# The node sum of a graph layer: eight wide fp32r products, or sixteen small fp32 products in column groups

### Which function is being tuned?

```python
def reference(x, adj, ...):
    x = _layernorm(x + _L0_gnn_ref(x, adj, adj, Wq, Wk, Wv, Wo))   # attention, 16 heads
    return _layernorm(x + _L1_gnn_ref(x, adj, router_w, router_b, expert_w, bn_gamma, bn_beta))

def _L1_gnn_ref(x, adj, ...):
    scores = x.mean(axis=1) @ router_w + router_b        # the node sum
    top1 = jnp.argmax(scores, axis=-1)
    support = jnp.einsum('bnh,bhk->bnk', x, expert_w[top1])
    out = jnp.einsum('bnm,bmk->bnk', adj, support)
    ...                                                  # batch norm per expert, relu
```

### What does the change do?

The sum reads x1 as it is, in fp32, in sixteen products of 128 columns that go to four column groups of one bank, at step (8,0) behind the products with V. The lower parts of x1 are made one step later, in (8,1) and (8,2), and wait for the sum. The router's weights are loaded once. The chunks' costs and slots are set anew.

```diff
+SUM_AT = (8, 0)
-COST = {"sum-": 0.7, "route-": 0.1}
-HALF_SLOTS = [4, 4] * 2 + [3, 3] * 4 + [4, 0] + [3, 3] + [2, 1.5] + [3.3, 3.3] * 7
+COST = {"sum-": 0.0, "route-": 0.1}
+HALF_SLOTS = [4, 4] * 2 + [3, 3] * 4 + [4, 0] + [3, 3] + [1.5, 0.9] + [3.2, 3.2] * 7
...
-            elif name == "sum-":
-                wait(eng, dve_lo["X"], b, NT, c + 1 - NT)
-                for part in (x1t, x1_lo_home(b)):
-                    mm = eng.matmul(bank[:, :], ones_r[:, :].to_broadcast([P, P]), part[:, c, :],
-                                    start=(c == 0 and part is x1t), stop=(c == NT - 1 and part is not x1t))
...
+        def pe_sum(eng, b, kind, kind_before):
+
+            bank = bank_at(b, ("sum-", 0))
+            wait_bank(eng, b, ("sum-", 0), kind, kind_before)
+            eng.wait_ge(pool_const, CONSTS)
+            wait(eng, dve_x1, b, NT, 0)
+            parts = [x1_home(b)[:, t, :] for t in range(NT)]
+            for part in parts:
+                for c in range(DT):
+                    mm = eng.matmul(bank[c * HD:(c + 1) * HD, 0:P], ones[:, :].to_broadcast([P, HD]),
+                                    part[:, c * P:(c + 1) * P], start=(part is parts[0]), stop=(part is parts[-1]),
+                                    tile_position=(0, c * HD))
+            mm.then_inc(pe["sum"], 1)
...
                 if closes:
                     pe_pv(eng, b, u // 2 - 1)
+                if (u, j) == SUM_AT and has_prev and attends:
+                    pe_sum(eng, b, kind, kind_before)
...
-                wait(eng, ld_rw, b, 16, 0)
-                eng.tensor_tensor_reduce(out=bank[0:E, :], in0=bank[0:E, :], in1=stage[0:E, 0, :], scale=1.0 / N, scalar=0.0,
+                eng.wait_ge(ld_rw, 16 * DT)
+                eng.tensor_tensor_reduce(out=bank[:, 0:P], in0=bank[:, 0:P], in1=router[:, :], scale=1.0 / N, scalar=0.0,
                                          op0=ALU.mult, op1=ALU.add, accum_out=score).then_inc(dve_mean, 1)
...
-                if u == 8 and j in (0, 1) and has_prev:
-                    if j == 0:
+                first = 1 if attends else 0
+                if u == 8 and j - first in (0, 1) and has_prev:
+                    if j == first:
                         wait(eng, act_hi["X"], b, NT, 0)
                         if b < B:
+                            wait(eng, pe["sum"], b, 1, 0)
                             wait(eng, st_x1, b, 16, 0)
                         else:
                             wait(eng, pe["pv"], b, PAIRS, 0)
-                    for t in (2 * j, 2 * j + 1):
+                    for t in (2 * (j - first), 2 * (j - first) + 1):
                         dve_low(eng, x1_lo_home(b)[:, t, :], x1_home(b)[:, t, :], x1t[:, t, :]).then_inc(dve_lo["X"], 1)
```

More of the change, by code:

```diff
@@ L126, in build_gnn_layers @@
         small = sb("small", [P, 64])
-        ones_r = sb("ones_r", [P, 1], F32R)
+        router = sb("router", [P, P])
+        home_row = sb("home_row", [P, E])
         eps_c = small[:, 1:2]
+        ones = small[:, 2:3]
         rb, iota4 = small[:, 4:8], small[:, 8:12]
         ln_std, ln_rstd = small[:, 24:28], small[:, 28:32]
-        score = small[0:E, 20:21]
+        score = small[:, 20:21]
         ln_var, ln_half = small[:, 12:16], small[:, 16:20]
@@ L203, in dram @@
             return ap[bass.ds(b + off, 1)].rearrange(f"a d1 {rest} -> (a d1) {rest}")
+        CONSTS = 10 + E
         def present(name, has_prev, has_next, attends):
@@ L299, in pe_chunk @@
             bank = bank_at(b, task)
+            if name == "sum-":
+                if c == 0 and b == B:
+                    pe_sum(eng, b, kind, kind_before)
+                return
             if c == 0 and b == B and name == "O-":
@@ L340, in pe_chunk @@
                     wait(eng, dve_mean, b, 1, 0)
-                    mm = eng.matmul(bank[:, 0:E], score.to_broadcast([E, P]), ident[0:E, 0:E], start=True, stop=True)
+                    mm = eng.matmul(bank[:, 0:E], score.to_broadcast([P, P]), home_row[:, :], start=True, stop=True)
                     mm.then_inc(pe["route"], 1)
@@ L345, in pe_chunk @@
                     wait(eng, pool_at, b, NT, 0)
+                if i == 0:
+                    wait(eng, dve_lo["X"], b, NT, c + 1 - NT)
                 mm = three_pass(eng, bank[:, :], lambda h: (x1t, x1_lo_home(b))[h][:, c, i * P:(i + 1) * P],
@@ L838, in sp_slot @@
                 wait(eng, dve_xt, b, DT, DT)
-                wait(eng, dve_mean, b, 1, -1)
                 eng.dma_start(stage[:, :, :], dram(adjT, b, -1).rearrange("(t p) n -> p t n", p=P))\
@@ L871, in sp_slot @@
                 stack(eng, b, 1, 3)
-            if u == 0 and not attends:
-                wait(eng, pool_at, b, NT, 0)
-                eng.dma_start(stage[0:E, 0, :], router_w).then_inc(ld_rw, 16)
             if u == 7 and has_prev and attends:
@@ L877, in sp_slot @@
                 eng.dma_start(dram(x1_dram, b, -1).rearrange("t p n -> p t n"), x1[:, :, :]).then_inc(st_x1, 16)
[L878 to L881, removed]
             if u == 7 and has_next:
@@ L952, in sp_last @@
             if u == 10:
-                wait(eng, dve_mean, b, 1, 0)
                 wait(eng, pool_at, b, NT, 0)
@@ L981, in sp_tail @@
             if u == 11:
-                wait(eng, dve_mean, b, 1, 0)
+                wait(eng, pool_at, b, NT, 0)
                 fetch_x1(eng, 12)
@@ L1065, in _ @@
             sp.dma_start(stage[:, :, :], xT[1].rearrange("(t p) n -> p t n", p=P)).then_inc(ld_xt, 16)
+            sp.wait_ge(pool_const, CONSTS)
+            for c in range(DT):
+                sp.dma_start(router[c * HD:c * HD + E, :], router_w[:, c * P:(c + 1) * P]).then_inc(ld_rw, 16)
             sp.wait_ge(dve_split, 6)
@@ L1098, in _ @@
             pool.memset(ident[:, :], 0.0).then_inc(pool_const, 1)
-            pool.memset(ones_r[:, :].bitcast(F32), 1.0).then_inc(pool_const, 1)
+            pool.memset(ones[:, :], 1.0).then_inc(pool_const, 1)
             pool.memset(eps_c[:, :], EPS).then_inc(pool_const, 1)
@@ L1105, in _ @@
                                pattern=[[-1, P]], channel_multiplier=1).then_inc(pool_const, 1)
+            pool.memset(router[:, :], 0.0).then_inc(pool_const, 1)
+            pool.memset(home_row[:, :], 0.0).then_inc(pool_const, 1)
+            for c in range(DT):
+                pool.wait_ge(pool_const, 6 + E + c)
+                pool.affine_select(out=home_row[:, :], in_=home_row[:, :], compare_op=ALU.not_equal, fill=1.0,
+                                   base=-c * HD, pattern=[[-1, E]], channel_multiplier=1).then_inc(pool_const, 1)
             graphs(pool, pool_slot)
@@ L1309 @@
     ]
-    nc = bacc.Bacc("TRN2", target_bir_lowering=False, num_devices=1, dynamic_dma_scratch_size=1024)
+    nc = bacc.Bacc("TRN2", target_bir_lowering=False, num_devices=1, dynamic_dma_scratch_size=512)
     arrays, args = {}, []
```

### Where does the old version spend its time?

One profiled execution on the slowest core, in us unless ns is written; L12 is line 12 of the kernel. 1 busy time (PEld: TensorE's weight loads), 2 busy tenths in 40 slices (PEclk: granted clock), 3 DMA queues, 4 the chain that ended last, 5 costly groups with the idle time before them and its releaser, 6 DMA issues.

```text
span 2373.7 us, 48551 instructions
## 1 busy us (share of the span) xinstructions
PE 2191.6 (92%) x14496; PEld 1704.6 (72%) x14496; DVE 1677.4 (71%) x4296; ACT 1638.1 (69%) x3876; POOL 1747.5 (74%) x3196
## 2 busy tenths in 40 slices
PE   5789999999999999999999999999999999998864
PEld 3557677777777777777777777777777777776653
DVE  4676868677676867767685867767686776867568
ACT  3676777676676767677676767767676766767357
POOL 3778878787777878777787878777787877777224
PEclk8889999999999999999999999999999999999987
DMA  5897574756657484665657475665747566564877
GB/s 178 270 289 222 156 228 135 252 150 185 192 159 222 140 259 133 201 189 178 194 151 244 139 234 157 193 195 154 227 141 254 140 186 197 175 198 143 319 279 288
DMA packets 212900, 471.60 MB, mean 199 GB/s; under 512 B 40800, under 2 KB 48992, under 8 KB 205856
## 3 DMA queue, kind: packets, MB, share of 16 engines
q1 hardware_dynamic: 211872, 467.45, 63.9%
q10 hardware_dynamic: 768, 1.05, 0.2%
HBM read 269.11 MB, written 65.01 MB: 141 GB/s over the span
## 4 chain that ended last, share of the span: by engine, by line
PE 69%; POOL 10%; DVE 9%; issue 4%; SPq 3%; DMA 2%; ACT 2%; ACTq 0%; POOLq 0%; DVEq 0%
PE t_bank L392 14%; PE p_bank L292 12%; PE p_bank L293 12%; PE p_bank L294 12%; PE o_bank L411 9%; PE s_bank L370 7%; POOL fold L785 5%; POOL fold L787 3%; POOL fold L792 2%; SPq L816 2%; DVE xt L645 1%; DMA qk_w<-qk_split 1%; DVE att L591 1%; PE o_bank L402 1%; DVE sup L645 0%
## 5 line engine op out<-in xcount | busy, mean ns | idle before, releaser
L785 POOL TENSOR_TENSOR fold<-att 128x256 f32<-128x256 f32 x1024 | 766.2, 748 | 348.0 <-DVE nmax L591 248.8
L591 DVE CUSTOM_DVE_ANT_0 att<-s_bank,adj_t 128x512 f32<-128x512 f32 x1024 | 693.7, 683 | 362.2 <-PE s_bank L370 361.6
L485 ACT ACTIVATE att<-att,nmax 128x512 f32<-128x512 f32 x1024 | 738.5, 722 | 165.3 <-POOL fold L785 158.8
L551 ACT ACTIVATE pt<-t_bank 128x512 f32<-128x512 f32 x832 | 490.6, 596 | 367.6 <-PE o_bank L411 252.5
L392 PEld LDWEIGHTS t_bank<-ident,att 128*128 128x128 f32 x4096 | 503.4, 142 | 192.4 <-issue 66.7
L392 PE MATMUL t_bank<-ident,att 128*128 128x128 f32 x4096 | 630.4, 277 | 11.7 <-ACT pt L551 7.0
L787 POOL TENSOR_TENSOR fold<-fold 128x128 f32<-128x128 f32 x1024 | 501.3, 490 | 80.3
L370 PE MATMUL s_bank<-k_stack,q_stack 128*128 128x512 f32 x1024 | 498.0, 487 | 62.7 <-DVE nmax L591 51.5
L792 POOL TENSOR_TENSOR fold<-fold 128x64 f32<-128x64 f32 x1024 | 356.5, 348 | 80.2
L370 PEld LDWEIGHTS s_bank<-k_stack,q_stack 128*128 128x128 f32 x1024 | 197.9, 193 | 82.0 <-DVE nmax L591 57.5
L411 PE MATMUL o_bank<-pt,v 128*32 128x256 f32 x4096 | 248.0, 383 | 3.6 <-issue 2.7
(11 more groups left out here) (371 smaller groups left out, 3689.8 us busy)
## 6 DMA issues: line engine op xcount, KB each, us to landing
q_stack<-qk_t SPq DMA_DIRECT2D x1024, 64.0 KB, 3.5
k_stack<-qk_t SPq DMA_DIRECT2D x1008, 64.0 KB, 2.0
qk_w<-qk_split SPq DMA_DIRECT2D x121, 512.0 KB, 5.3
slot_a<-expert_split SPq DMA_DIRECT2D x16, 2048.0 KB, 8.0
slot_b<-vo_split SPq DMA_DIRECT2D x15, 2048.0 KB, 7.8
slot_a<-vo_split SPq DMA_DIRECT2D x15, 2048.0 KB, 9.5
stage<-in_xT SPq DMA_DIRECT2D x16, 1024.0 KB, 5.7
adj_t<-in_adj SPq DMA_DIRECT2D x64, 256.0 KB, 7.9
```

Of the source, the lines that this page charges most:

```text
L485: eng.activation(att[:, u % 4, j, :], att[:, u % 4, j, :], ACT.Exp, bias=nmax[:, u % 4, j:j + 1], scale=-1.0, accum_out=rsum[:, u % 4, j:j ...
L551: eng.activation(pt[:, j, :, (u % 2) * P:(u % 2 + 1) * P], t_bank[r % 2][:, :].rearrange("p (m n) -> p m n", m=NT), ACT.Copy).then_inc(act ...
L591: eng.tensor_tensor_reduce(out=att[:, u % 4, j, :], in0=s_bank[r % 2][:, :], in1=adj_t[:, t, :], scale=-2.0, scalar=3.0e38, op0=ALU.add, o ...
L785: eng.tensor_tensor(fold1[:, :], a[:, 0:256], a[:, 256:512], ALU.add).then_inc(pool_fold1, 1)
```

### How long did it take before?

| | before |
|---|---|
| median of 3 runs | 2375.19 us (2374.22 to 2376.87) |
| span of the profiled execution | 2373.7 us |
| TensorE (PE) busy | 2191.6 us, 92% |
| VectorE (DVE) busy | 1677.4 us, 71% |
| ScalarE (ACT) busy | 1638.1 us, 69% |
| GpSimd (POOL) busy | 1747.5 us, 74% |
| TensorE's share of the chain that ended last | 69% |
| products with V, 128 groups (L411) | 248.0 us busy |
| TensorE's waits for the logits (L591) before scores | 51.5 us in 52 waits |

### What was predicted before the run?

TensorE was taken to set the pace in the body, with VectorE close behind around the node sum. From 2375 us, 14 us lost over 15 graphs and 3 us gained at the end gave 2386, stated as 2384 us, range 2363 to 2398.

### Did it help?

The edit cost 1.3% of the run time.

The changed kernel takes 2406.51 us (median, 2402.53 to 2407.63) where the kernel before takes 2374.7 us: slower, ratio 1.0129 with a 95% interval of 1.0117 to 1.0142. The profiled execution of the changed kernel has a span of 2400.7 us, 27.0 us more than before.

The account below looks back on a forecast made before the run.

Parts of the forecast that it names:

- That VectorE's queue sets the pace of the changed stretch: Behind the node sum: scores of step (9,2) wait for VectorE's lengthened queue, ending at 1226.4 for 1225.46, 0.9 us lost per graph.
- What TensorE saves: At the node sum: sixteen small products take 0.95 us for 1.85 us, so TensorE's work falls by 0.9 us per graph.
- The queue's length: VectorE behind the sum: 6.95 us, plus 1.4 us for another pair of lower parts and 0.25 us for the reduction: 8.6 us.
- S's first product also waits, but inside that time: S's first product waits behind VectorE's queue for K's lower part, within the time already counted, so no further loss.
- The last graph: The sum leaves the path behind the lower parts, after a 6.62 us wait: about 3 us gained, some lost to low clock.
- The faster case: Slack hides VectorE's longer queue: 0.9 us per graph and 3 us at the end gained, 2359 us; chance of faster 0.26.

### Why the prediction had the direction and missed the size

The main cause: the lower parts of x1 are made one step later. Before, VectorE made the first pair of them beside TensorE's products with V, where it had been idle, and only the second pair stood in its queue behind these products:

```profile
1213.74 1.93 PE L411 MATMUL o_bank<-pt,v 128*32 128x256 f32 x32
1214.62 1.73 DVE L645 TENSOR_TENSOR x<-x,x1t 128x512 fp32r<-128x512 f32 x2 [0.67 <-DMA x_kept<-x]
```

After, both pairs stand in the queue, and TensorE waits for its end. (The queue is VectorE's work from the first logits behind the products with V to the end of the fourth, which free the bank for the scores of step (9,2).) With the new sum put ahead of those products, the kernel took 2374.27 us with the lower parts early and 2409.32 us with them one step late, and nothing else differed. The changed kernel took 2406.51 us, the kernel before 2374.7.

- **That VectorE's queue sets the pace of the changed stretch: right.** The prediction said that VectorE's next logits start 0.92 us after TensorE's products with V and the sum behind them (measured 0.92), that another pair of lower parts is added to the queue and that the scores of step (9,2) wait for its end. In the changed kernel they do. Of the eight kernels measured, the two with a queue of 7.2 us have graphs of 136.1 to 136.2 us, the two with 8.0 to 8.2 us graphs of 136.5 to 136.6, and the four with 9.1 to 9.5 us graphs of 138.2 to 138.8.
- **What TensorE saves: right.** Estimated 0.95 us for the sixteen small products, measured 0.99 us, for 1.85 us of the wide ones. The Trainium skill, "TensorEngine Tiling (Array Packing)", Overview and Tiling Modes, says that a tile 32 columns wide divides the array into four that work independently. The trace agrees: the 32 recorded products (two for each of the sixteen) take 273 ns each, and all end within 1.06 us.
- **The queue's length, the step that failed: mis-sized by 0.8 us per graph.** The prediction took 8.6 us for it (6.95 us of one graph, 1.4 us for another pair, 0.25 us for the sum's reduction). In the graph read here it was 9.36 us, and from its end to the end of the scores of (9,2) it took 0.47 us where 0.3 had been reckoned. The operations were costed at what they had taken in one graph of the trace before, and they take longer where they now stand: the two pairs of lower parts 3.59 us where two times 1.36 had been reckoned, the weights 0.92 us for 0.58, the lower part of the attention's output 0.60 for 0.46; one small operation gave 0.5 us back. A part of the error was in the sample: the pair that was read, 1.43 us with its overlap, is one of the four shortest of the fifteen in that place, which take 1.41 to 1.69 us with a median of 1.62. The durations go with the folds, the additions by which GpSimd sums the attention's rows. In the last graph, which has no folds, a lower part takes 0.68 us; in the body the median is 0.86 before and 0.94 after. The rows of the kernel before (first) and of the changed kernel (min/median/max ns):

```profile
L645 DVE TENSOR_TENSOR x<-x,x1t x60: 681/864/1248, 262.1 to 2169.0; 128x512 fp32r<-128x512 f32 x60
L667 DVE TENSOR_TENSOR x<-x,x1t x60: 679/941/1225, 263.9 to 2201.3; 128x512 fp32r<-128x512 f32 x60
L667 DVE TENSOR_TENSOR v<-adj_t,x1t x4: 683/684/693, 2274.7 to 2276.5; 128x512 fp32r<-128x512 f32 x4
```

  and GpSimd beside the first pair, where the fold of 128x128 takes 0.78 us and not the 0.46 us of the one before it:

```profile
815.62 0.46 POOL L811 TENSOR_TENSOR fold<-fold 128x128 f32<-128x128 f32 x1
...
817.44 0.78 POOL L811 TENSOR_TENSOR fold<-fold 128x128 f32<-128x128 f32 x1
818.30 0.65 POOL L816 TENSOR_TENSOR fold<-fold 128x64 f32<-128x64 f32 x1
```

  The Trainium skill, "GPSIMD Engine Reference", Specifications, says that GpSimd shares its interfaces to SBUF with VectorE and contends with VectorE's instructions that have two SBUF inputs. These rows agree: a lower part has two such inputs, and it is slower beside the folds, as are the two folds of 0.78 and 0.65 us. Two runs bear on it as well. With VectorE making K's lower part first, fourteen pairs beside which 0.25 to 0.80 us of folds ran took 1.41 us, and fifteen beside 1.6 us of folds 1.82. With only the lower parts made a step later in the kernel before, the queue was 7.7 to 8.0 us in nine graphs and 9.26 in two, of the same operations; there pairs beside 1.2 us of folds took 1.41 us too, so the length of the overlap alone does not give the cost. No run took the folds away, so how much of the queue's length is theirs is read from durations and not tested.
- **"S's first product also waits, but inside that time": right.** That wait, for K's lower part, is the largest new one by name, 24.2 us in 13 records. With VectorE making K's lower part ahead of those of x1 it was gone, others took its place, and the kernel took 2409.68 us. With the old costs and slots put back in the changed kernel, so that S starts a step later, it was gone too, and the kernel took 2402.63 us. And with the sum ahead and the lower parts early it was as large, 24.2 us in 14 records, at a time of 2374.27 us.
- **A wait that the sum left out: 0.5 us per graph.** S's second tile uses the bank of the first and waits for its lower part, which stands behind the queue. This wait rose from 0.95 to 1.44 us. The prediction ended its account at the scores of (9,2). In the mean a graph lost 2.13 us (3.00 us more of waits, 0.87 us less of the rest) where 0.9 had been predicted, and 15 graphs 32 us for 14.
- **The last graph: right in size, half of it by luck.** The prediction took the sum off the path behind the lower parts and put 3 us on it, some of it to be lost to the low clock. From the end of its products for O to the end of the execution it takes 135.1 us before and 131.8 after: 3.3 us. The sum did end 3.3 us sooner: its wait was 5.04 us for 6.62, and it took 1.86 us for 3.55. But M's products then began only 1.6 us sooner: the choice of the expert, whose weights M loads, comes on VectorE behind S's first tile, and this took 1.5 us longer, with more of its products at the low clock. The other 1.6 us came from M, whose first eight products ran at the low clock before and not after. Of the two rows below, the granted clock (third number from the end) of M's first 3 us is 0.52 before (the row of 2263.40) and 1.00 after. No step of the prediction had this.

```profile
2273.96 1.94 PE L373 MATMUL p_bank<-adj_t,small 128*32 128x128 f32 x32 [5.04 <-DVE adj_t L769]
...
2292.07 0.47 PE L297 MATMUL p_bank<-sup,slot_a 128*128 128x512 f32 x1 [2.88 <-DMA slot_a<-expert_split]
```

```profile
2263.40:2266.40 3.00, 2.97 (x7) 2.38 (x8) 0.00 (x0) 0.00 (x0) 0.00 (x0) 0.52 1.04 393
2292.00:2295.00 3.00, 2.93 (x13) 2.44 (x14) 0.00 (x0) 0.00 (x0) 0.00 (x0) 1.00 1.05 399
```

- **The faster case, a queue hidden by slack: only in part so.** A queue 0.9 to 1.0 us longer cost 0.4 to 0.5 us per graph, but one 1.9 to 2.3 us longer cost 2.1 to 2.7. And even with the lower parts early and the queue back at 7.20 us the shorter sum brought nothing: TensorE's 0.89 us per graph came back as 0.94 us of waits for VectorE, and the time was that of before. There the products of the old sum had filled time in which TensorE otherwise waits.

Two things are not settled. Moving the lower parts late costs 35 us beside the new sum, but 8 us beside the old one (2382.65 us). Their queues differ, 9.19 and 8.03 us. In a graph beside the old sum, compared with one of the changed kernel operation by operation, 1.2 us lie in the durations of the same operations and 0.2 us in the place of the sum's reduction; why they meet the folds less often beside the old sum wasn't tried. And no run showed an order of VectorE's work in which the shorter sum pays: with the second pair of lower parts put in step (8,2) the kernel took 2379.63 us, where 2357 was expected. The lower parts early together with the old slots, where S's first product doesn't wait for K's lower part, were not tried.

### What carries over to other kernels?

Before taking work from the busiest engine, look at which wait ends next in that stretch: 0.9 us of TensorE per graph was worth nothing, because its waits for VectorE grew by as much. When an operation is moved, see what its engine did in the place that it leaves and in the place that it comes to: a pair of lower parts was free beside the products with V, and in the queue behind them it counted with its whole time. A price read from one graph may be a low one: the same pair took 1.4 to 1.9 us, by what GpSimd did beside it. And the wait with the largest sum in the list is not the loss until it has been removed: here two runs removed it, and the time stayed.

### What did the runs show of the hardware?

TensorE's granted clock made graphs with the same waits differ by 1.6 us. Two graphs of the changed kernel, one after the other, from sum to sum (us, busy time and count of TensorE, weight loads, VectorE, ScalarE and GpSimd, granted clock, share of DMA, GB/s):

```profile
674.66:813.67 139.01, 132.20 (x918) 102.90 (x914) 97.10 (x253) 96.55 (x230) 106.50 (x197) 0.99 0.60 183
813.67:951.11 137.44, 130.63 (x919) 101.77 (x915) 97.89 (x253) 96.55 (x230) 106.26 (x197) 1.00 0.62 184
```

The waits of both are 3.1, 1.9, 1.4 and 0.3 us, at the same places. In the first, wide products start 0.43 us apart for some 3 us after the wait of 1.43 us, and not 0.23, which is the lower of the two clocks, 1.2 GHz; in the second they don't. The five microseconds around this place, in the same columns:

```profile
688.00:693.00 5.00, 4.87 (x19) 3.91 (x19) 3.82 (x15) 2.37 (x7) 4.04 (x8) 0.66 0.65 199
827.00:832.00 5.00, 4.86 (x32) 3.86 (x36) 4.79 (x16) 2.37 (x7) 4.24 (x9) 1.00 0.67 196
```

In the changed kernel the two kinds of graph alternate, with 0.99 and 1.00 over the whole graph. The loss is not from this: before, eight of the ten graphs have 0.99. But it is 0.8 us per graph in the mean, so kernels that differ by less than 1 us per graph should not be ranked by their times alone: of the three slowest, two have a lower mean clock (0.966 and 0.970) than the changed kernel (0.972).
